# Extra products that nobody reads on TensorE in five places, and one Gelu ahead of the experts

**Profiler page.** How to read it: one execution, slowest core, us unless ns; L and a number is a source line. 1 busy time by engine, 2 the same in 40 slices (tenths; PEclk the granted TensorE clock), 3 DMA queues, 4 the chain that set the end, 5 groups by cost and what they waited for, 6 DMA issues and landing times. The chain is left out here.

```text
span 1278.9 us, 32609 instructions
## 1 busy us (share of the span) xinstructions
PE 1148.3 (90%) x11271; PEld 983.0 (77%) x11271; DVE 984.3 (77%) x1824; ACT 848.8 (66%) x1676; POOL 583.6 (46%) x832
## 2 busy tenths in 40 slices
PE   4599999999999999999883379999999999999865
PEld 4478888888777777776552279999999999999843
DVE  2458888888899888888646868888888888888545
ACT  2245665556566666666440279999999998999645
POOL 3004655556545545535221124554454455455358
PEclk9679999999999999999675589999999999999989
DMA  5776788778887887775200486677677667667175
GB/s 129 169 174 165 183 171 186 179 196 193 186 188 189 182 184 171 177 179 147 48 18 19 141 295 221 226 250 226 218 250 237 221 232 247 205 238 246 47 229 175
DMA packets 144390, 234.52 MB, mean 183 GB/s; under 512 B 21280, under 2 KB 114976, under 8 KB 138144
## 3 DMA queue, kind: packets, MB, share of 16 engines
q1 hardware_dynamic: 132512, 203.77, 59.2%
q0 software_dynamic: 10048, 28.85, 6.8%
q10 hardware_dynamic: 1728, 0.53, 0.2%
HBM read 175.98 MB, written 56.39 MB: 182 GB/s over the span
## 5 line engine op out<-in xcount | busy, mean ns | idle before, releaser
L438 ACT ACTIVATE probs<-t_bank 128x768 f32<-128x768 f32 (+1 forms) x256 | 235.2, 919 | 220.5 <-PE t_bank L752 117.2
L1437 DVE TENSOR_TENSOR wl<-w_raw,wh 128x512 fp32r<-128x512 f32 x312 | 215.1, 691 | 23.8 <-ACT wh L1403 2.6
L1403 ACT ACTIVATE wh<-w_raw 128x512 fp32r<-128x512 f32 x312 | 198.9, 639 | 7.3 <-PEq L999 7.3
L550 DVE TENSOR_REDUCE maxima<-s_bank 128x4 f32<-128x1024 f32 x128 | 156.0, 1219 | 42.5 <-PE s_bank L715 41.8
L1479 PE MATMUL h_bank<-xh,wh 128*128 128x256 f32 x624 | 180.5, 289 | 1.5 <-DVE xl L1441 1.5
L1431 DVE TENSOR_TENSOR hl<-h,hh 128x256 fp32r<-128x256 f32 x312 | 132.9, 426 | 60.3 <-ACT h L1393 55.1
L1479 PE MATMUL h_bank<-xl,wh 128*128 128x256 f32 x624 | 177.3, 284 | 0.0
L1479 PE MATMUL h_bank<-xh,wl 128*128 128x256 f32 x624 | 176.8, 283 | 0.0
L1461 PE MATMUL y_bank<-wh,hl 128*128 128x256 f32 x624 | 176.0, 282 | 0.0
L1461 PE MATMUL y_bank<-wh,hh 128*128 128x256 f32 x624 | 175.6, 281 | 0.2 <-DVE hl L1431 0.2
L1461 PE MATMUL y_bank<-wl,hh 128*128 128x256 f32 x624 | 175.3, 281 | 0.0
(11 more groups left out here) (275 smaller groups left out, 2850.4 us busy)
## 6 DMA issues: line engine op xcount, KB each, us to landing
w_raw<-in_L_xattn_e_w_dram SPq DMA_DIRECT2D x78, 1024.0 KB, 7.6
q_stack<-qk_bounce SPq DMA_DIRECT2D x64, 256.0 KB, 4.2
k_stack<-qk_bounce SPq DMA_DIRECT2D x64, 256.0 KB, 7.0
qk_bounce<-q_hi SPq DMA_DIRECT2D x64, 128.0 KB
qk_bounce<-q_lo SPq DMA_DIRECT2D x64, 128.0 KB
qk_bounce<-k_hi SPq DMA_DIRECT2D x64, 128.0 KB
qk_bounce<-k_lo SPq DMA_DIRECT2D x64, 128.0 KB
q_stack<-qk_bounce SPq DMA_DIRECT2D x64, 128.0 KB, 4.7
```

What stands on the lines that cost most here:

```text
L438: a.activation(probs[g % 2][:, 2 * (p % 2):2 * (p % 2) + 2].rearrange("p h a s -> p h (a s)")[:, :, 0:cols], t_bank[:, :].rearrange("p (h ...
L550: v.tensor_reduce(maxima[s][:, :, half, :, i].rearrange("p q c -> p c q"), s_bank[:, :].rearrange("p (c q k) -> p c q k", c=2, q=ST), axis ...
L1403: a.activation(piece(wh[near.parity], j), piece(w_raw[near.parity], j), ACT.Copy).then_inc(act_w, 1)
L1437: v.tensor_tensor(piece(wl[near.parity], j), piece(w_raw[near.parity], j), piece(wh[near.parity], j).bitcast(F32), ALU.subtract).then_inc( ...
```

**Timings so far.**

| what | value |
|---|---|
| time, median of 3 runs | 1286.16 us (1285.32 to 1288.95) |
| the profiled execution | 1280.75 us, span 1278.9 us |
| busy share: TensorE, VectorE, ScalarE, GpSimd | 90%, 77%, 66%, 46% |
| mean granted TensorE clock (1 is full) | 0.93 |
| granted clock, 660 to 680, 700 to 720, 740 to 760, 760 to 780 us | 0.59, 0.50, 0.80, 1.00 |
| products of 128 x 256 in the 20 us from 780 us, with TensorE always busy | 171, so 0.12 us from one to the next |
| TensorE idle before the weight products at 610.62 and 635.69 us, for ScalarE | 1.60 and 1.41 us |
| VectorE's last instruction of the routing ends | 729.72 us |
| first product of the experts on gathered rows; table load of the Gelu | 743.42 us; at 745.13 us, 1.28 us long |
| last product of the experts; first instruction of the combination | 1209.00 us; 1218.73 us |

**Reference program.**

```python
x = _layernorm(x + _attn(x, x, x, ..., causal=True), ln1_g, ln1_b)          # H = 16 heads of 16
x = _layernorm(x + _attn(x, encoder_output, encoder_output, ..., False), ln2_g, ln2_b)
x = _layernorm(x + _moe(x, router_w, router_b, e_w1, e_b1, e_w2, e_b2), ln3_g, ln3_b)

def _moe(x, rw, rb, w1, b1, w2, b2):                                        # E, K, FF = 8, 2, 1024
    ...
    h = jax.nn.gelu(jnp.einsum('td,edf->etf', xf, w1) + b1[:, None, :], approximate=False)
    eo = jnp.einsum('etf,efd->etd', h, w2) + b2[:, None, :]
    out = jnp.einsum('etd,te->td', eo, combine)
```

**Patch.** TensorE gets products whose results nobody reads: in each of the last three items of attention five of 128 x 256 in slots 1 to 5; 14 of 128 x 128 at the end of the routing; 32 ahead of the experts' first block; 76 of 128 x 256 behind the last one; 14 ahead of the combination's first batch. ScalarE gets one Gelu of one column ahead of the experts.

```diff
+            def keep_warm(n):
+                for k in range(n):
+                    pe.matmul(misc[0][:, 0:S], w_hi["cq"][:, k % DC, 0:P], xt_hi[:, k % DC, :], start=True, stop=True)
+
             for c in CYCLES:
...
                         scores(smax, p)
+                    if there(now) and proj >= ITEMS and 1 <= p <= 5:
+
+                        wait(eng, act_m, 2 * now + 2)
+                        wait(eng, act_v, ITEMS)
+                        keep_warm(5)
                     if p == 0:
...
             last.then_inc(inverted, 1)
+            for n in range(14):
+                pe.matmul(total_bank[:, 0:P], tables.ident[:, :], tables.ident[:, :], start=True, stop=True)
...
+        first_gelu = sb("first_gelu", [P, 1])
...
             a = nc.scalar
+            a.activation(first_gelu[:, :], ident[:, 0:1], ACT.Gelu)
             def cycle(c):
...
                         last.then_inc(pe_x, 1)
+            for n in range(32):
+                pe.matmul(y_bank[0][0][:, 0:P], ident[:, :], ident[:, :], start=True, stop=True)
             run_blocks(eng, cycle)
+            eng.wait_ge(act_h, FJ * NBLK)
+            for n in range(76):
+                pe.matmul(h_bank[0][:, 0:BLK], wh[0][:, 0:P], xh[0][:, 0, :], start=True, stop=True)
...
             eng.wait_ge(x2_back, 64)
+            for n in range(14):
+                pe.matmul(y[3][:, 0, 0:P], ident[:, :], ident[:, :], start=True, stop=True)
             for b in range(B):
```

**After the run.** Run time went down by 1.1%.

The kernel with the change takes 1273.76 us (median of 4 runs, 1270.37 to 1276.79) against 1286.97 us before (4 runs): ratio 0.9888, 95% interval 0.9862 to 0.9914, so 13 us faster by the medians. The profiled execution took 1276.79 us with a span of 1275.0 us, the slowest of its four runs, while the profiled execution of before was faster than any of its timed runs. The two spans therefore differ by 3.9 us only, and the traces have to be compared stage by stage.

A forecast was written before the change was run, and what follows sets the result against it. The bound differs by place; in attention's last three items TensorE itself binds once its clock drops to 0.50. Terms 6.5 - 1 + 1 + 1 + 2 = 9.5 us, from 1286.2 to 1276.7; predicted 1277 us, range 1268 to 1287.

The forecast's parts named there:

- the main term: Attention's last three items: products filling TensorE's idle gaps keep its clock up, 12 us less costs, net gain 6.5 us.
- the routing: End of the routing: 14 four-pass products outlast VectorE's closing chain, an estimated loss of 1 us.
- the entry to the experts: Start of the experts' part: 1 us counted for a warm clock and at most 1 us for the early Gelu.
- the combination: At the end: the first batch runs at full instead of half clock, gain 2 us.
- The price of the products: Attention's slots 3, 4, 5, where TensorE has no gap: 0.6 us per five products, about 5.4 us over three items.
- the table load: Entry to the experts: the early Gelu takes the 1.28 us load off ScalarE's first hidden tile, 1 us at most.
- The clock at the entry: Experts' start: a warm clock would give 2 us, but waiting for gathered rows may let it drop, so 1 counted.
- GpSimd's chain starts after it: Combination: GpSimd's chain, which sets the end, starts after the first batch, so a faster batch gives 2 us.
- The 76 products behind the experts: Behind the experts' last block: they end about 1218.1 us, before the next part can start at 1218.7, costing nothing.

The follow-up runs named there:

- the two halves: Attention's 75 products alone, and the whole change without them, each against the kernel before: ratios 0.9952 and 0.9990.

**Why the prediction was right, and where its terms were not.**

The forecast was 1277 us, 9.5 us faster than before; measured were 1273.76 us, 13 us faster. The direction was right and the main term was right in its net size. That the sum came out near is in part luck: by the stages of the traces the routing cost nothing where a loss of 1 us was counted, the entry to the experts gave 3.7 us instead of 2, and the combination nothing instead of 2; these three errors nearly cancel.

The main cause is the clock in attention's last three items. Before, it fell to 0.50 (1.2 GHz) in the middle of them and TensorE, with the same work at half speed, set the pace. With the products it stayed at 1.00 (2.4 GHz) in both traces of the whole change. Items 29 to 31 and the tail took 84.2 to 85.4 us in three traces with the products and a mean of 91.2 us in four traces without: 6.5 us. With these products alone the kernel was 6.2 us faster (ratio 0.9952, 0.9935 to 0.997). The forecast for this term was 6.5 us, from 12 us that the clock gives back in the items less 5.4 us that the products cost. The net agrees, but it is made up otherwise: the items gave 5.0 us net, and with a cost of about 4.8 us, my estimate of three times the 1.6 us measured in item 31, they gave back some 10 us, not 12; another 1.6 us lie behind the items (29.1 us in the mean of the four traces, 27.6 in the three), which the forecast left out. That it is the clock and not the order of the work was shown with the same products 8 columns wide: the clock fell to 0.50 and the three items took 76.6 us, against 57.8 with these products at full width alone. The Trainium skill ("TensorE: Matmul & The Clock Gate", Part 1) says that "the default state is throttled, and activity releases the throttle"; the traces agree in so far as 0.50 stands with the gaps and 1.00 with the products. But not all activity releases it: TensorE was shown busy 4.00 of 4.00 us from 624 to 628 us both in the kernel before and with the 8 columns, at a clock of 0.50.

The price of the products was expected at 0.6 us for each group in slots 3 to 5, so 1.8 us an item. Measured in item 31, where three traces have a full clock, it was 16.76 and 16.75 us against 15.18 without those three groups: 1.6 us. The forecast took these groups for pure cost, and there it was wrong: with products in slots 1 and 2 only, item 29 lost the clock and took 24.1 us instead of 20.6. Both variants ended equal (0.9942 and 0.9952).

The routing was put down as a loss of 1 us and cost nothing: the clock rose from 0.50 to 1.00 during the 14 products (726 to 730 us), and they ended at 730.23 us, together with VectorE's chain. From the prefix product to the experts' start every trace shows 31.9 to 32.0 us.

The entry to the experts was the term most mis-sized: forecast 2 us, of which 1 for the clock and 1 for the table load, measured 3.7 us (from the part's start to the experts' last product, 479.1 us in the mean of four traces without any change there, 475.4 in three with all of it). Of this 3.0 us lie ahead of the first product and 0.7 behind it. In one trace each, the Gelu alone brought the last product 1.4 us sooner and the products ahead of the experts alone brought nothing; so the products paid some 2.3 us, but only where the Gelu had the rows land sooner. The table load itself, taken off the first hidden tile, paid nothing that shows: from the first to the last product 466.3 us with the Gelu alone, 465.6 to 466.1 in four traces without it. What the forecast did not see is that the early Gelu moves the landing of the gathered rows. The traces of all nine executions order themselves by when GpSimd's second gather was ready against the 4 MB load that SyncE issues. Without the Gelu the gather was ready 0.7 us behind the load's issue (4.08 against 3.33 us after the start) and the rows landed at 10.5 to 10.9 us; with it, 0.3 us behind, at 8.6 to 8.8 us; in the one trace where the load was issued 0.5 us after it, by 7.1 us. With the Gelu alone the rows landed at 8.8 us, with the products but without the Gelu at 10.9. So the Gelu is the cause of the earlier landing by experiment, and the race with the load is only argued, from the order: no run moved the load by itself. Why the gathers themselves take 1.16 and 1.10 us with the Gelu and 1.30 and 1.39 without is open: that VectorE's conversions ran beside them, as I had thought, does not fit, since with the Gelu they overlap the second and quicker gather. The table load itself took 1.28 us in either place. The Trainium skill ("ScalarE: Activation LUTs", What ACT_TABLE_LOAD costs) gives about 1283 ns for it, and the trace agrees; the drain of about 1380 ns that it adds to a switch does not show behind the load, where ScalarE's next instruction started 0.01 us later (731.79 against 730.50 + 1.28).

The clock at the entry was a matter of luck, as the forecast feared: it held into the first block in one of three traces with the 32 products and the Gelu, and was down to 0.50 in two, where the rows came a little later. Where it held, the last product came 1.1 to 1.2 us sooner (474.7 us into the part against 475.8 and 475.9).

The combination was forecast at 2 us and gave nothing: 60.35, 60.17 and 61.82 us with its products, 60.15 to 61.95 without. The first batch did run at full clock in the two traces of the whole change, 1.13 us instead of 2.04 for its first product; in the third trace with these products, where attention's were left out, its rows came 1.9 us after the products' end and the clock was down again before the second batch (1.91 us for the same product). But GpSimd's chain is set by the second batch, and with the whole change that began 7.8 and 7.6 us into the part instead of 7.7, since it waited for its rows. The step that failed is "GpSimd's chain starts after it": the row of before showed the second batch directly behind the first, which hid that its data was no earlier. The 76 products behind the experts cost nothing, as forecast: 9.5 us from the last real product to the combination's start in every trace.

What stays open is 3 us. The stages account for 6.5 + 3.7 = 10.2 us of 13, and the two halves timed alone for 6.2 + 1.3 = 7.5 us, while the whole was measured twice at 0.9888 and 0.9875, 13.2 and 13.7 us by the medians. The halves' intervals are wide: together they reach 13.8 us, and the interval of the whole begins at 11.1. The traces are single executions, too: before attention's item 29 all nine kernels run the same code, and in their traces that point comes between 604.7 and 614.4 us. From that point to the end the one trace of before took 674.2 us and the two of the whole change 660.6 and 661.9, which is 12.9 us and would leave nothing open; the 10.2 us come of the other traces without the products, which were shorter in the items. Which of them is the usual case no run here shows.

**What to carry to other kernels.**

Where two engines take turns and TensorE falls idle, look at the granted clock of the stretch before anything else: products that nobody reads can hold it, and they are cheap where TensorE waits anyway, but each group in a slot without a gap costs nearly its full length (1.6 us for three groups), and groups that do not hold the clock are pure loss (12.7 us for fifteen of them here). A warm clock ahead of a part is worth nothing if the first data comes long after the products end (3.5 us after them, with the clock down again, it gave nothing here), or if the next data is what the chain waits for; ask of the second batch, not of the first, when its rows land. Loading an activation table early can be worth something by what it shifts, where its own 1.28 us paid nothing (the rows landed 2 us sooner here), so look at which transfers race each other at the start of a part.

**What the runs showed of the hardware.**

- Five products of 128 x 8 took 1.23 us at a clock of 0.50, 0.22 us from one to the next; a product of 256 columns has 0.21 us to the next at that clock, and 0.12 us at 1.00. The narrow ones saved no time from one to the next and did not hold the clock, although TensorE was shown busy 4.00 of 4.00 us.
- The clock held across an idle 1.48 us in slot 4 of item 29 with the products in slot 3, and was at 0.54 (624 to 628 us) behind a wait of 2.61 us without them.
- Where a gather was ready 0.4 us sooner, with a 4 MB load issued beside it, its 256 rows landed 2 us sooner (8.8 against 10.9 us); that the first brings the second is not shown by a run of its own.
- Identical code ahead of item 29 ended up to 9.7 us apart in nine traces, 0.8% of the kernel, which is why single traces were compared by stage.
